# Routing ranks of a two-block graph and mixture-of-experts kernel: running sums of the picks on VectorE, two rank matmuls on TensorE

**Trace summary.** How to read it: one execution, slowest core, us unless ns; L and a number is a source line. 1 busy time by engine, 2 the same in 40 slices (tenths; PEclk the granted TensorE clock), 3 DMA queues, 4 the chain that set the end, 5 groups by cost and what they waited for, 6 DMA issues and landing times. The chain is left out here.

```text
span 1405.8 us, 22299 instructions
## 1 busy us (share of the span) xinstructions
PE 907.6 (65%) x5441; PEld 476.4 (34%) x5442; DVE 927.4 (66%) x2431; ACT 797.0 (57%) x1345; POOL 768.3 (55%) x735
## 2 busy tenths in 40 slices
PE   2138866878886229999992255555551589999900
PEld 1124433444443204544551022222230234554400
DVE  4986668999998617777772345555665457777705
ACT  0367756777776217888881234555541468888700
POOL 3321112287775757777776011266656677777740
PEclk9999988999999559999996555555555799999955
DMA  8311222012020144644330511122101364433319
GB/s 224 120 61 53 67 80 57 16 37 54 26 60 22 43 129 95 140 101 87 85 85 18 184 39 32 37 64 64 51 29 45 81 135 117 93 87 87 75 43 315
DMA packets 218104, 113.84 MB, mean 81 GB/s; under 512 B 150236, under 2 KB 203630, under 8 KB 217232
## 3 DMA queue, kind: packets, MB, share of 16 engines
q1 hardware_dynamic: 189312, 72.20, 21.8%
q0 software_dynamic: 18176, 34.14, 7.0%
q10 hardware_dynamic: 10512, 6.29, 1.7%
HBM read 43.85 MB, written 53.18 MB: 69 GB/s over the span
## 5 line engine op out<-in xcount | busy, mean ns | idle before, releaser
L621 POOL DMA_INDIRECT slots<-ROWS,pos x256 | 268.5, 1049 | 91.5 <-issue 71.7
L1400 POOL DMA_INDIRECT results<-e2ys,e2home x156 | 169.0, 1083 | 47.6 <-issue 42.4
L1400 POOL DMA_INDIRECT results<-e1ys,e1home x156 | 168.7, 1082 | 47.6 <-issue 44.2
L1284 POOL TENSOR_TENSOR a_Z<-a_Z,a_H 128x512 f32<-128x512 f32 x48 | 71.5, 1490 | 167.8 <-ACT a_Z L1012 167.5
L1465 ACT ACTIVATE e1hf<-psum,VT 128x512 f32<-128x512 f32 x156 | 107.3, 688 | 73.2 <-PE psum L352 63.6
L1483 DVE SCALAR_TENSOR_TENSOR e1hs<-e1hf,e1hs 128x512 f16<-128x512 f32 x156 | 104.2, 690 | 60.9 <-ACT e1hs L1470 60.1
L1483 DVE SCALAR_TENSOR_TENSOR e2hs<-e2hf,e2hs 128x512 f16<-128x512 f32 x156 | 103.7, 690 | 42.6 <-ACT e2hs L1470 40.8
L1465 ACT ACTIVATE e2hf<-psum,VT 128x512 f32<-128x512 f32 x156 | 107.1, 688 | 37.7 <-PE psum L352 22.6
L1668 POOL TENSOR_TENSOR c_rs<-c_var,mhalf 128x12 f32<-128x12 f32 (+2 forms) x19 | 37.8, 1988 | 152.1 <-DVE c_var L1925 119.5
L350 PE MATMUL psum<-a_hT,WHH 128*128 128x512 f16 x144 | 60.4, 419 | 53.7 <-ACT a_Z L1012 40.8
L1470 ACT ACTIVATE e2hs<-e2hf 128x512 f16<-128x512 f32 x156 | 92.8, 620 | 0.0
(11 more groups left out here) (348 smaller groups left out, 2666.4 us busy)
## 6 DMA issues: line engine op xcount, KB each, us to landing
c_G<-results SPq DMA_DIRECT2D x32, 256.0 KB, 3.2
d_G<-results SPq DMA_DIRECT2D x32, 256.0 KB, 6.1
slots<-slots SPq DMA_DIRECT2D x16, 264.0 KB
a_raw<-in_L_ffn_W_dram SPq DMA_DIRECT2D x16, 256.0 KB, 3.1
kept<-a_cut SPq DMA_DIRECT2D x16, 256.0 KB, 2.5
slots<-ROWS,pos POOLq DMA_INDIRECT x256, 2.3
W<-kept SPq DMA_DIRECT2D x2, 2048.0 KB, 10.0
out_dram<-X ACTq DMA_DIRECT2D x16, 256.0 KB, 5.9
```

The costliest lines, as they stand in the source:

```text
L621: pool.indirect_dma_start(out=slots, out_offset=bass.IndirectOffsetOnAxis(ap=k["pos"][:, c, t:t + 1], axis=0), in_=k["ROWS32"][:, t, :], i ...
L1284: pool.tensor_tensor(Z[p % 2][:, :], Z[p % 2][:, :], H[p][:, :], ALU.mult).then_inc(zh_sb, 1)
L1400: pool.indirect_dma_start(out=k["results"][m], out_offset=bass.IndirectOffsetOnAxis(ap=home[:, GT * b + q:GT * b + q + 1], axis=0), in_=ys ...
```

**Old kernel.**

- median of 3 runs: 1408.92 us (1406.96 to 1409.48)
- profiled execution, its own time: 1407.66 us
- its span: 1405.8 us
- mean granted TensorE clock: 0.806
- busy: PE, DVE, ACT, POOL: 907.6, 927.4, 797.0, 768.3 us
- 100 to 480 us (gated graph): PE, DVE, ACT busy: 288.0, 318.0, 254.5 us of 380
- 840 to 1070 us (relational): PE, DVE, ACT busy: 118.5, 135.3, 110.7 us of 230

**Reference program.**

```python
x = x + L0_gnn(layernorm(x), adj, ...)      # 3 layers: m = h @ w; aggr = A^T m; h = GRU(aggr, h)
x = x + L0_ffn(layernorm(x), ...)           # 8 experts, ReLU, top 2
x = x + L1_gnn(layernorm(x), nodemask, adj, ...)
x = x + L1_ffn(layernorm(x), ...)           # 8 experts, GELU, top 2

# routing, in both ffn layers
topk_scores, topk_idx = jax.lax.top_k(gate_scores, 2)
topk_probs = jax.nn.softmax(topk_scores, axis=-1)
out = out + combine[..., e:e + 1] * y_e     # for each expert e
```

**Patch.** After the second choice VectorE now forms running sums of `both` along the tiles, by adding the array to itself shifted by 1, 2, 4 and, for 16 tiles, 8 tiles. Three buffers of `T // 2 + T + 1` tiles of 8 fp16 numbers take turns; their leading half tiles stay zero, and two new memsets (`empty_runs`) zero them once a stage. The last sum also goes one tile to the right of the data, so that it starts with a zero tile: tile t holds the sum over tiles before t. TensorE multiplies `both` by the triangle as before and this sum by ones in one matmul. `picked` is signalled after the last add.

```diff
+        self.pad = T // 2
+        size = (self.pad + T + 1) * E
+        self.runs = sb("runs", [P, 3 * size], F16)[:, :] if runs is None else runs[:, 0:3 * size]
+        self.run = [self.runs[:, v * size:(v + 1) * size].rearrange("p (t e) -> p t e", e=E) for v in range(3)]
+        self.both = self.run[0][:, self.pad + 1:, :]
+        self.past = self.run[2 if T == 16 else 1][:, self.pad:, :]
...
-    dve.tensor_tensor(R.both[:, 0:T, :], R.hot[:, 0, 0:T, :], hot, ALU.add).then_inc(R.picked, 1)
+    link(dve.tensor_tensor(R.both, R.hot[:, 0, 0:T, :], hot, ALU.add))
+
+    src, far = R.run[0], 1
+    while far < T:
+        dst = R.run[2] if src is R.run[1] else R.run[1]
+        i = dve.tensor_tensor(dst[:, R.pad:, :], src[:, R.pad:, :], src[:, R.pad - far:R.pad + T + 1 - far, :], ALU.add)
+        src, far = dst, 2 * far
+        if far < T:
+            link(i)
+    i.then_inc(R.picked, 1)
+
+def empty_runs(dve, R):
+    linked(dve, R)(dve.memset(R.runs, 0.0))
...
-    pe.matmul(o[:, 0:T, :], k["before"][:, :], R.both[:, 0:T, :], start=True, stop=False, skip_group_check=True)
-    for t in range(T):
-        i = pe.matmul(o[:, t + 1:T + 1, :], k["ones"][:, :], R.both[:, t:t + 1, :].to_broadcast([P, T - t, E]),
-                      start=False, stop=t == T - 1, skip_group_check=True)
+    pe.matmul(o[:, 0:T, :], k["before"][:, :], R.both, start=True, stop=False, skip_group_check=True)
+    i = pe.matmul(o, k["ones"][:, :], R.past, start=False, stop=True, skip_group_check=True)
...
                     if it == 0:
                         dve.wait_ge(second_kept, 16)
+                        empty_runs(dve, Q)
```

More of the change, by code:

```diff
@@ L505, with __init__ @@
 class Route:
-    def __init__(self, nc, ctx, k, tag, T, room=None):
+    def __init__(self, nc, ctx, k, tag, T, room=None, runs=None):
         def sb(name, shape, dt=F32):
@@ L523, in __init__ @@
         self.row = sb("row", [P, 2, T])
-        self.both = sb("both", [P, T, E], F16)
+        self.pad = T // 2
[4 more added lines that the diff above has]
+        self.past = self.run[2 if T == 16 else 1][:, self.pad:, :]
         self.chain, self.picked, self.gapped, self.ranked, self.weighed, self.placed = (
@@ L772, in gated_graph @@
         n_q = 6 * T * E
-        Q = Route(nc, ctx, k, "q", T, spare[:, 0:n_q])
-        B = Blocks(nc, ctx, k, "q", spare[:, n_q:])
+        Q = Route(nc, ctx, k, "q", T, spare[:, 0:n_q], spare[:, 2 * n_q:3 * n_q].bitcast(F16))
+        B = Blocks(nc, ctx, k, "q", spare[:, n_q:2 * n_q])
         raw = [sb(f"a_raw{j}", [P, HID], F32)[:, :] for j in two]
```

**Effect.** Run time stayed within half a per cent, up by 0.38%.

The changed kernel took 1413.01 us, the median of 25 runs (1408.98 to 1415.91), beside 1407.32 us for the kernel before (26 runs, 1402.78 to 1409.48). The ratio is 1.0038 with a 95% interval of 1.0031 to 1.0045: 5.3 us slower (4.4 to 6.3, the ratio times 1407.3 us). The profiled execution took 1412.56 us with a span of 1410.7 us, 4.9 us over the span before.

A forecast was written before the change was run, and what follows sets the result against it. VectorE was taken to bound the gated graph stage. 3.0 × 0.8 to 3.9 × 0.8, plus 0.3 and up to 0.5, gave +2.7 to +3.9 us; the lower end, from 1408.9 us, gave 1411.6 us, range 1407.8 to 1414.8 us.

The forecast's parts named there:

- TensorE's saving is worth nothing: Gated graph stage: sixteen matmuls removed, 0.70 us of TensorE, save about 0.6 us a batch, worth almost nothing.
- The adds cost 0.9 to 1.3 us a batch in all: Gated batches: four more fp16 VectorE adds on 136 columns, each with a wait of about 0.03 us.
- Four fifths of it would stay: Three gated batches inside the loop: of 2.7 to 3.9 us, four fifths stay; light steps' waits under 1 us absorb the rest.
- The memset adds 0.3 us: The memset adds some 0.3 us, once.
- The relational stage adds 0 to 0.5 us: Three more adds, at most 1.0 us a batch, fall where VectorE then idles 3.76 us; 0 to 0.5 us in all.
- The last gated batch is off the path: Fourth gated batch: VectorE places it by 486.81 us, while GpSimd goes on with sends to 495.67 us.

**Why the prediction was right, and what it left out.**

The main cause: VectorE was given four more adds in each gated batch and three in each relational one, and around the three gated batches inside the loop it is the engine that everything else waits for. In the traces the adds take 1.06 us a gated batch, three times, and 0.69 us in one relational batch: 3.9 us (3.21 + 0.69) of the 5.3 us by which the kernel became slower (1.0038, 1.0031 to 1.0045). With the change in the gated stage alone the kernel was 3.8 us slower, in the relational stage alone 0.7 us (with an interval that includes no change), and with the adds kept and the 17 and 9 matmuls put back 4.2 us. Making the gated adds twice doubled the steps to 2.11 to 2.14 us.

**TensorE's saving is worth nothing: right.** The argument was that VectorE comes to the next sum later than TensorE has it ready. With the adds kept and the matmuls put back, the graph step's sum starts 3.73 us after the sum of the picks; with two matmuls it is 3.73 us as well, and before the change it was 2.67 us. The matmuls that went had taken 0.70 us a batch there. Only in the last gated batch, behind the graph steps, did VectorE get its ranks sooner: it waited 0.50 us for them, and 1.31 us before the change or with the matmuls put back. That was lost in the next wait of VectorE, of over 16 us in each of these kernels.

**The adds cost 0.9 to 1.3 us a batch in all: right.** Four adds with their waits cost 1.06 us. The 0.230 us of one with 136 fp16 columns and the 0.202 us of one with 72 are 0.44 ns a column, against 1.0 ns between the fp32 sums of 128 and 64 columns (0.291 and 0.225 us); so the fp16 add runs about two columns in the time of one, but most of a short add is fixed. The Trainium skill, on the page VectorE: DVE Perf Modes, in the section The TRN2 errata — SBUF-src ops pay a fixed extra latency per instruction, gives (N + 151) / 0.96 ns for an fp32 add, and in the section The perf-mode tier table (the rule you actually need) the 2× mode for bf16 operands; by an estimate from both, with fp16 taken for bf16, 136 columns are (68 + 151) / 0.96 = 228 ns. The trace agrees, with 0.230 us.

**Four fifths of it would stay: the term that was mis-sized.** At the batches and up to 432 us all of it stayed. The light steps behind a batch show waits of 0.2 to 0.9 us, but these are waits of VectorE for a result whose own chain of work started from a VectorE instruction that was late; the chain moves along and the wait stays as long as it was (0.18 us before, 0.19 us after). The rows of the changed kernel show the shortest such chain:

```profile
279.49 0.68 DVE L1137 TENSOR_TENSOR a_TT<-a_TT,psum 128x512 f32<-128x512 f32 x1
280.20 0.72 ACT L1034 ACTIVATE a_TT<-a_TT,gru_b 128x512 f32<-128x512 f32 x1
280.96 1.49 DVE L1143 SCALAR_TENSOR_TENSOR a_TT<-a_TT,a_Y 128x512 f32<-128x512 f32 x1 [0.19 <-ACT a_TT L1034]
```

ScalarE starts 0.03 us after VectorE's sum has ended, and VectorE then waits for ScalarE. Idle time absorbs a delay only if what ends it does not itself hang on the delayed engine. The 3.44 us that VectorE idles in a relational batch, 3.76 us before, are of that other kind: what ends that wait did not move with the adds, and the wait gave them back (the trace is 3.48 us behind ahead of that batch, 3.79 us behind the adds, and 3.48 us again after the wait). At the end of the gated stage about 0.35 us of the 3.21 came back at one wait of VectorE (1.36 us before, 1.01 us in every kernel with gated sums); so in this trace nearer nine tenths stayed than four fifths, and why this wait shrank is open.

**The memset adds 0.3 us: wrong, it adds nothing.** It takes 0.31 us once, but the trace is as far from the trace before after that step as ahead of it (−0.53 us both times). The comparison that follows it runs beside a GpSimd operation and ends 0.15 us after that operation in both traces (262.69 and 262.54 us before, 262.16 and 262.01 us after). It started later behind the memset and took 0.51 us in place of 0.75 us.

**The relational stage adds 0 to 0.5 us: a little low.** The forecast looked at one batch, with 3.76 us of idle time, and took the others for the same. The light steps at the end of the stage are different: ScalarE waits there for a VectorE result that comes right after the adds, and the wait grew from 1.07 to 1.76 us in the one batch where that matters.

**The last gated batch is off the path: right.** It was placed at 489.89 us, 8.5 us before GpSimd had sent the last row of that stage.

**The sum.** Three batches at 0.9 to 1.3 us are 2.7 to 3.9 us, as the forecast has them, but its sum starts from 3.0 us; from 2.7 us its lower end is +2.5 us and not +2.7 us. The time was nearer than the reasoning: the forecast difference was +2.7 us and the measured one is 4.4 to 6.3 us, above all that the terms add up to (+3.9 us at most). The forecast of 1411.6 us is only 1.4 us off because it was added to 1408.9 us, and the kernel before measured 1407.3 us over 26 runs. That 1413.0 us fell inside 1407.8 to 1414.8 us is due to the width of the range, and slower by over 0.2%, which is what was measured, had been given a chance of 0.45 beside 0.47 for no change.

**The rest.** The adds account for 3.9 us. A half-clock stretch of TensorE behind the first batch took 0.95 us in the changed kernel's trace, but a like stretch took as much in the kernel whose gated stage is that of before; with the adds and the old matmuls there were two such stretches, from 307 and from 317 us, and neither cost VectorE anything. The end of the gated stage gave back 0.95 us in the changed kernel. Two stretches outside the batches added 0.8 us each: from 504.5 to 841.6 us, which is mostly the first expert layer, and from 1109 us to the end, in the second. Whether a part of the remaining 0.5 to 2.4 us belongs to the change, by way of where later work falls, or is the scatter of builds and runs, was not settled: each kernel left one trace, and such stretches differ by up to 2 us between them.

**What to carry to other kernels.**

Trading sixteen tiny matmuls for four tiny vector adds is a trade of 0.70 us against 1.06 us, and it is worse than that when the vector engine is the one in demand: compare the engines in the stretch where the work stands, not over the whole span. Before counting on idle time to hide new work, look at what ends it: if that result hangs on the engine that gets the work, the idle time moves along and hides nothing. And look at one batch of each kind of step, those at the end of the loop included.

**What the runs showed of the hardware.**

TensorE's granted clock was half for short stretches in the gated stage at places that differ between kernels with the same work there: around 312 to 318 us (0.72 in that window) before, and around 302 to 312 us (0.83) and 322 to 326 us (0.60) where only the relational stage had been changed. Such a stretch cost VectorE 0.95 us there, which is nearly as much as one batch of adds, and nothing in the kernel with the adds and the old matmuls (0.66 in the window from 306 to 311 us, 0.72 from 316 to 322 us); a single trace can't tell it from an effect of a change. With the adds made twice, TensorE's matmuls stood idle for 1.39 and 1.72 us behind the first batch and then took 0.61 to 0.63 us in place of 0.38. With the adds made once the waits there were 0.33 and 1.72 us, and the matmuls kept 0.38 us. Each was seen in one trace, so that the longer wait brought the half clock about is likely but not shown.

The mean granted clock of a run, 0.78 or 0.80, was decided ahead of the routing in the six traces. From 30 to 98 us TensorE is busy for 15 to 17 us of 68, and its clock there is 0.50 in the two traces with a mean of 0.78 and 1.00 in the four with 0.80 or more. The runs at the higher clock were not the faster ones: at the higher level the medians were 1410.3 us (4 runs) for the kernel before and 1413.3 us (9) for the changed one, at the lower 1407.8 us (24) and 1412.3 us (18).

Sixteen matmuls of 128 down to 8 columns took 0.70 us together at the full clock, 44 ns each, though each row gives about 0.2 us; the duration of one short matmul overstates what it costs in a row of them by more than four times.

A VectorE instruction that waits for the one before it starts about 0.03 us after that one has ended, and one that does not starts up to 0.09 us before. In the changed kernel the four linked adds run from 270.26 to 271.28 us, and the graph step behind them starts at 271.19 us. By an estimate from these, about 0.12 us of the 0.26 us that an add of the chain costs is the price of the link (0.03 + 0.09).

The fp32 comparison ahead of the sums takes 1.36 us beside a GpSimd tensor operation in the three gated batches of the loop, before and after the change, and 0.28 us in the last batch. The timeline after shows both:

```profile
267.17 1.61 POOL L1302 TENSOR_TENSOR a_Z<-a_Z,a_H 128x512 f32<-128x512 f32 x1 [5.16 <-ACT a_Z L1029]
267.57 1.36 DVE L578 TENSOR_TENSOR W<-W,q_top 128x128 f32<-128x128 f32 x1
```

It ends 0.15 us after the GpSimd operation. The Trainium skill, on the page SBUF — State Buffer, section SBUF: two separate sides, says that a VectorE operation with two SBUF inputs and a GpSimd operation that reads SBUF exclude each other on a shared pair of ports for a whole instruction; the trace agrees, with 1.36 us beside such an operation and 0.28 us without. The sixteen new gated adds did not meet one: they average 0.230 us.
